# A three-layer decoder kernel: half of the tokens normalised by ScalarE, casts moved, and a product split in PSUM

**Trace summary.** How to read it: one execution, slowest core, us unless ns; L and a number is a source line. 1 busy time by engine, 2 the same in 40 slices (tenths; PEclk the granted TensorE clock), 3 DMA queues, 4 the chain that set the end, 5 groups by cost and what they waited for, 6 DMA issues and landing times.

```text
span 175.9 us, 2648 instructions
## 1 busy us (share of the span) xinstructions
PE 153.6 (87%) x867; PEld 107.7 (61%) x867; DVE 118.5 (67%) x285; ACT 90.0 (51%) x183; POOL 84.3 (48%) x128
## 2 busy tenths in 40 slices
PE   7998956877938999999998889999999999999750
PEld 2776943534525568685875666777687877777330
DVE  0385599995696210705457996999764799998973
ACT  2355735951320245246398765666456556665731
POOL 8508719949999400000025507555504765555400
PEclk9999999855555555569999999999999999999997
DMA  5689255000000000003302422431070233431022
GB/s 151 171 230 348 74 237 156 0 0 0 4 0 0 0 4 0 0 11 128 113 15 61 156 70 60 132 112 54 28 221 26 95 141 118 123 124 34 2 60 60
DMA packets 9433, 14.59 MB, mean 83 GB/s; under 512 B 1566, under 2 KB 4398, under 8 KB 9164
## 3 DMA queue, kind: packets, MB, share of 16 engines
q1 hardware_dynamic: 9132, 13.90, 25.3%
q10 hardware_dynamic: 288, 0.52, 1.0%
HBM read 13.84 MB, written 0.59 MB: 82 GB/s over the span
## 4 chain that ended last, share of the span: by engine, by line
PE 63%; DVE 16%; issue 11%; POOL 5%; DMA 2%; ACT 2%; DVEq 0%; POOLq 0%
PE bank L621 6%; PE bank L623 6%; PE bank L622 6%; PE bank L632 5%; POOL ek L779 5%; PE bank L634 3%; PE bank L633 3%; PE bank L516 3%; PE bank L490 3%; DVE xb L845 2%; PE bank L322 2%; PE bank L315 2%; PE bank L503 2%; PE bank L474 2%; DMA pT<-comb_d 2%
## 5 line engine op out<-in xcount | busy, mean ns | idle before, releaser
L779 POOL TENSOR_TENSOR ek<-ek,pT 128x512 f32<-128x512 f32 x30 | 40.1, 1338 | 66.1 <-ACT ek L1066 66.1
L1034 DVE TENSOR_TENSOR alo<-late,stacks 128x512 fp32r<-128x512 f32 x34 | 39.0, 1147 | 0.8 <-ACT stacks L1066 0.7
L1029 DVE SCALAR_TENSOR_TENSOR late<-bank,b_sb,ek 128x512 f32<-128x512 f32 x34 | 25.5, 750 | 12.3 <-POOL ek L779 5.8
L1066 ACT ACTIVATE ek<-bank,b_sb 128x512 f32<-128x512 f32 x34 | 23.3, 685 | 13.5 <-PE bank L623 13.5
L1066 ACT ACTIVATE stacks<-late 128x512 fp32r<-128x512 f32 x34 | 21.4, 630 | 15.1 <-DVE late L1029 15.0
L621 PE MATMUL bank<-x2hi,w1hi 128*128 128x512 f32 x68 | 27.7, 407 | 1.4 <-DVE late L1029 1.4
L623 PE MATMUL bank<-x2hi,w1lo 128*128 128x512 f32 x68 | 26.8, 395 | 0.0
L622 PE MATMUL bank<-x2lo,w1hi 128*128 128x512 f32 x68 | 26.7, 393 | 0.0
L1066 ACT ACTIVATE pT<-bank 128x308 f32<-128x308 f32 (+1 forms) x32 | 7.4, 302 | 20.6 <-PE bank L503 20.6
L632 PE MATMUL bank<-stacks,w2hi 128*128 128x512 f32 x34 | 15.1, 444 | 2.6 <-DVE alo L1034 2.5
L621 PEld LDWEIGHTS bank<-x2hi,w1hi 128*128 128x128 f32 x68 | 12.8, 188 | 6.8 <-DVE late L1029 2.7
(11 more groups left out here) (182 smaller groups left out, 276.7 us busy)
## 6 DMA issues: line engine op xcount, KB each, us to landing
pT<-comb_d SPq DMA_DIRECT2D x30, 256.0 KB, 3.3
early<-w1T_d SPq DMA_DIRECT2D x1, 1536.0 KB, 6.2
late<-w2T_d SPq DMA_DIRECT2D x1, 1088.0 KB, 4.9
early<-w1T_d SPq DMA_DIRECT2D x1, 640.0 KB, 5.4
early<-xT_d ACTq DMA_DIRECT2D x2, 256.0 KB, 4.5
x_sb<-x_d SPq DMA_DIRECT2D x1, 512.0 KB, 8.6
out_d<-y SPq DMA_DIRECT2D x4, 128.0 KB, 1.8
wA_sb<-wA_d SPq DMA_DIRECT2D x1, 256.0 KB, 4.0
```

Source lines behind the costliest of these rows:

```text
L779: pool.tensor_tensor(gl[:, n % 2, :], gl[:, n % 2, :], comb_bc[:, s, e % UPL, :], ALU.mult).then_inc(S["gc_ready"], 1)
L1029: dve.scalar_tensor_tensor(out=a[:, n % 2, :], in0=bank[2 + n % 2][:], scalar=b1_sb[:, u, 0:1], in1=gl[:, n % 2, :], op0=add_, op1=mul_).t ...
L1034: dve.tensor_tensor(alo[:, n % R, :], a[:, n % 2, :], ahi[:, n % R, :].bitcast(F32), sub_)\
L1066: return nc.scalar.activation(out, in_, f, **kw)
```

**Timings so far.**

- median of 3 runs: 178.17 us (175.91 to 179.33)
- the profiled execution: 177.64 us
- its span, first to last instruction: 175.9 us
- mean granted TensorE clock: 0.867
- PE busy: 153.6 us, 87% of the span
- PEld busy: 107.7 us, 61%
- DVE busy: 118.5 us, 67%
- ACT busy: 90.0 us, 51%
- POOL busy: 84.3 us, 48%
- DMA: 14.59 MB, mean 83 GB/s

**Computes.**

```
x = layernorm(x + linear_attention(x))
logits = where(allowed, q k^T / sqrt(8), -1e10)      # 16 heads of 8
x = layernorm(x + softmax(logits) v Wo + bo)
comb = top-3 of softmax(x gate_w^T), made to sum to 1
h = x fc1_w^T + fc1_b;   xh, g = halves of h
a = gelu(g) * xh * mult                              # 17 blocks of 128: 15 experts, 2 shared
y = sum over blocks of comb * (a fc2_w^T + fc2_b)    # shared blocks with weight 1
out = layernorm(x + y)
```

**Change tried.** Both norms of the masked half are applied by ACT (`Identity` with a scale and a bias for each token) in place of DVE. The bias, minus mean times rstd, is made by one new DVE operation for the four tiles (`negated_means`). The second norm's statistics move up in DVE's list, to just behind `maxima(8)`, and the x2 split to behind `maxima(13)`. The high part of the router's weights and the copy `identr` go from DVE to ACT, the low part to POOL. On PE `x2_transposes(0)` moves to behind `scores_T(2)` and `router(0)` to behind the second `max_transposes`; `comb_transposes(0)` goes ahead of `scores_T(14)`. POOL no longer multiplies w2 by `mult`; it makes `x1b` first, then `glo`, `y2`, `w1lo`, a smaller memset, `w2lo`. ACT copies `w2hi` in four parts between the probabilities. In the feed-forward part `act_product` writes its result back into h's bank, `ahi` is ACT's copy from there times `mult`, and `alo` is DVE's product from there times `mult` minus `ahi`. There are three banks for h in place of two, and one comes free when `alo` is made. `oraw` lies in another buffer and waits for other readers.

```diff
+        nmr = sb("nmr", [P, 2, NT])
...
-        oraw = early[:, 2048:2048 + B * G * NS].rearrange("p (b g n) -> p b g n", b=B, g=G)
+        oraw = hisk[:].rearrange("p g n -> p (g n)").bitcast(F32).rearrange("p (b g n) -> p b g n", b=B, g=G)
...
-        a = eq
...
-        X2BANK = [1, 7]
-        LGBANK = [0, 6]
+        X2BANK = [5, 7]
+        LGBANK = [0, 7]
+        GBANK = [0, 1]
+        HBANK = [2, 3, 6]
...
+        def tiles_of(tensor, k0):
+            return tensor[:].rearrange("p (b k) -> p b k", b=B)[:, :, k0:k0 + 2]
+        def mean_of(tensor, k0):
+            return tensor[:].rearrange("p (b k) s -> p b k s", b=B)[:, :, k0:k0 + 2, 0]
+        def var_of(tensor, k0):
+            return tensor[:].rearrange("p (b k) s -> p b k s", b=B)[:, :, k0:k0 + 2, 1]
...
+                if b == 0 and u == 2:
+                    pe.wait_ge(S["x2lo_ready"], 1)
...
-            for n in range(0, 8, 2):
-                scores_T(n)
-                if n < 6:
-                    scores(10 + n)
-                if n == 4:
-                    pv(0, 0)
-                    pv(0, 1)
+            scores_T(0)
+            scores(10)
+            scores_T(2)
+            x2_transposes(0, 0)
+            x2_transposes(0, 1)
+            scores(12)
+            scores_T(4)
+            scores(14)
+            pv(0, 0)
+            pv(0, 1)
+            scores_T(6)
             max_transposes(1)
             pe.wait_ge(S["m_ready"], 32)
-            x2_transposes(0, 0)
-            x2_transposes(0, 1)
+            router(0)
             scores_T(8)
             pv(0, 2)
             pv(0, 3)
             scores_T(10)
             den_bc(0)
-            router(0)
             scores_T(12)
             pv(1, 0)
             pv(1, 1)
+            comb_transposes(0)
             scores_T(14)
-            comb_transposes(0)
             wo_x(0)
             pv(1, 2)
             pv(1, 3)
             den_bc(1)
...
-                    bk = bank[2 * part + n % 2]
-                    if n >= 2:
-                        pe.wait_ge(S["gelu_done" if part == 0 else "a_ready"], n - 1)
+                    if part == 0:
+                        bk = bank[GBANK[n % 2]]
+                        if n >= 2:
+                            pe.wait_ge(S["gelu_done"], n - 1)
+                    else:
+                        bk = bank[HBANK[n % 3]]
+                        if n >= 3:
+                            pe.wait_ge(S["alo_ready"], n - 2)
...
-                    r = nc.tensor.transpose(bank[6 + s][:, k * P:(k + 1) * P], yT[:, s, k * P:(k + 1) * P], ident[:])
+                    r = nc.tensor.transpose(bank[7 - s][:, k * P:(k + 1) * P], yT[:, s, k * P:(k + 1) * P], ident[:])
...
-            pool.wait_ge(S["ld_w2"], 16)
-            pool.wait_ge(S["ld_small"], 48)
-            for u in range(U):
-                pool.tensor_tensor(w2_sb[:, u, :], w2_sb[:, u, :], mult_sb[:, u:u + 1].broadcast_to([P, D]), ALU.mult)\
-                    .then_inc(S["w2m_ready"], 1)
-            for u in range(6):
-                w1lo_stage(u)
-            for t in (0, 1, 4, 5):
-                pool.wait_ge(S["cb_ready"], 1)
-                pool.wait_ge(S["x1_ready"], POS[t] + 1)
-                pool.tensor_tensor(y2[:, t, :], x1[:, t, :], cb[:, t // TPB, :], ALU.add).then_inc(S["y2a_ready"], 1)
             for n, t in enumerate((2, 3, 6, 7)):
                 pool.wait_ge(S["x1_ready"], POS[t] + 1)
                 pool.tensor_tensor(x1b[:, t, :], x1[:, t, :], bo_bc[:, 2, :], ALU.add).then_inc(S["x1b_ready"], 1)
-            for u in range(6, U):
+            pool.wait_ge(S["g_hi"], 1)
+            pool.tensor_tensor(glo[:], gate_sb[:], ghi[:].bitcast(F32), ALU.subtract).then_inc(S["g_lo"], 1)
+            for n, t in enumerate((0, 1, 4, 5)):
+                pool.wait_ge(S["cb_ready"], 1)
+                pool.wait_ge(S["x1a_ready"], n + 1)
+                pool.tensor_tensor(y2[:, t, :], x1[:, t, :], cb[:, t // TPB, :], ALU.add).then_inc(S["y2a_ready"], 1)
+            for u in range(U):
                 w1lo_stage(u)
             pool.wait_ge(S["w1lo_ready"], U)
-            pool.memset(on[:], 0.0).then_inc(S["c_on0"], 1)
+            pool.memset(on[:, :, :, 0:QB0], 0.0).then_inc(S["c_on0"], 1)
...
+            def negated_means(k, mv_, rs, n):
+                dve.wait_ge(S["rstd_ready" if k == 0 else "rstd2_ready"], n)
+                dve.scalar_tensor_tensor(out=tiles_of(nmr[:, k, :], 0), in0=mean_of(mv_, 0), scalar=-1.0, in1=tiles_of(rs, 0),
+                                         op0=mul_, op1=mul_).then_inc(S["nmr_ready"], 1)
...
+                if g == 2:
+                    negated_means(0, mv, rstd, 2)
...
                 maxima(n)
-                if n == 4:
-                    dve.wait_ge(S["ld_gate"], 16)
-                    dve.wait_ge(S["c_gate0"], 1)
-                    dve.tensor_copy(ghi[:], gate_sb[:]).then_inc(S["g_hi"], 1)
-                    dve.wait_ge(S["g_hi"], 1)
-                    dve.tensor_tensor(glo[:], gate_sb[:], ghi[:].bitcast(F32), sub_).then_inc(S["g_lo"], 1)
-                    dve.tensor_copy(identr[:], ident[:]).then_inc(S["c_ident16"], 1)
             maxima_split(0, 0)
             maxima(8)
-            first_apply(1)
+            dve.wait_ge(S["y2a_ready"], 4)
+            second_norm((0, 1, 4, 5), 0)
+            negated_means(1, mv2, rstd2, 1)
             maxima_split(0, 1)
             for n in range(9, 16):
                 maxima(n)
-                if n == XN:
-                    dve.wait_ge(S["y2a_ready"], 4)
-                    second_norm((0, 1, 4, 5), 0)
-                if n == XN + 1:
-                    second_apply((0, 1, 4, 5), 1)
+                if n == 13:
+                    x2_split(0)
             maxima_split(1, 0)
-            if XD == 0:
-                x2_split(0)
             maxima_split(1, 1)
-            if XD == 1:
-                x2_split(0)
...
-                if n == 0:
-                    dve.wait_ge(S["w2lo_ready"], U)
-                if n >= 2:
-                    dve.wait_ge(S["alo_ready"], n - 1)
-                dve.scalar_tensor_tensor(out=a[:, n % 2, :], in0=bank[2 + n % 2][:], scalar=b1_sb[:, u, 0:1],
+                dve.scalar_tensor_tensor(out=bank[HBANK[n % 3]][:], in0=bank[HBANK[n % 3]][:], scalar=b1_sb[:, u, 0:1],
                                          in1=gl[:, n % 2, :], op0=add_, op1=mul_).then_inc(S["a_ready"], 1)
             def act_lo(n):
                 dve.wait_ge(S["ahi_ready"], n + 1)
-                dve.tensor_tensor(alo[:, n % R, :], a[:, n % 2, :], ahi[:, n % R, :].bitcast(F32), sub_)\
-                    .then_inc(S["alo_ready"], 1)
+                dve.scalar_tensor_tensor(out=alo[:, n % R, :], in0=bank[HBANK[n % 3]][:], scalar=mult_sb[:, n % U:n % U + 1],
+                                         in1=ahi[:, n % R, :].bitcast(F32), op0=mul_, op1=sub_).then_inc(S["alo_ready"], 1)
...
+                    A(identr[:], ident[:], ACT.Copy).then_inc(S["c_ident16"], 1)
...
-                act.wait_ge(S["w1lo_ready"], U)
+                act.wait_ge(S["qs_ready"], G)
...
+            def w2hi_stage(u0, u1):
+                A(w2hi[:, u0:u1, :], w2_sb[:, u0:u1, :], ACT.Copy).then_inc(S["w2hi_ready"], 1)
+            act.wait_ge(S["nmr_ready"], 1)
+            for t in (0, 1, 4, 5):
+                A(x1[:, t, :], y[:, t, :], ACT.Identity, scale=rstd[:, t:t + 1], bias=nmr[:, 0, t:t + 1]).then_inc(S["x1a_ready"], 1)
+            act.wait_ge(S["ld_gate"], 16)
+            act.wait_ge(S["c_gate0"], 1)
+            A(ghi[:], gate_sb[:], ACT.Copy).then_inc(S["g_hi"], 1)
             act.wait_ge(S["ld_w1a"], 16)
             for k in range(3):
                 A(w1hi[:, 4 * k:4 * k + 4, :], w1_sb[:, 4 * k:4 * k + 4, :], ACT.Copy).then_inc(S["w1hi_ready"], 1)
             act.wait_ge(S["ld_w1b"], 16)
             A(w1hi[:, WA:U, :], w1_sb[:, WA:U, :], ACT.Copy).then_inc(S["w1hi_ready"], 1)
-            for k, (u0, u1) in enumerate(((0, 4), (4, 8), (8, WA), (WA, U))):
-                act.wait_ge(S["w2m_ready"], u1)
-                A(w2hi[:, u0:u1, :], w2_sb[:, u0:u1, :], ACT.Copy).then_inc(S["w2hi_ready"], 1)
+            act.wait_ge(S["mv2_ready"], 4)
+            rsqrt(var_of(mv2, 0), tiles_of(lnv2, 0), tiles_of(rstd2, 0), 1, ("lnv2_done", "rstd2_ready"))
+            act.wait_ge(S["ld_w2"], 16)
+            w2hi_stage(0, 4)
+            act.wait_ge(S["nmr_ready"], 2)
+            for t in (0, 1, 4, 5):
+                A(x2[:, t, :], y2[:, t, :], ACT.Identity, scale=rstd2[:, t:t + 1], bias=nmr[:, 1, t:t + 1]).then_inc(S["x2_ready"], 1)
             for n in range(16):
                 probabilities(n)
-                if n == XI:
-                    act.wait_ge(S["mv2_ready"], 4)
-                    rsqrt(var_of(mv2, 0), tiles_of(lnv2, 0), tiles_of(rstd2, 0), 1, ("lnv2_done", "rstd2_ready"))
-                if n == XF:
+                if n == 1:
+                    w2hi_stage(4, 8)
+                if n == 3:
```

(18 more changed lines are left out.)

12 lines of the change are left out of this document (4 added, 8 removed).

**Forecast.** It took waits among PE, DVE and ACT, including DVE work no score needs, then nearly PE's own pace in the items, as the bound. +1.6 - 3.9 + 0 - 2.3 = -4.6 gave a 173.4 us median, range 170.8 to 176.8.

**After the run.** New time over old: 0.959, so faster.

The changed kernel took 169.8 us (median of 4 runs, 169.7 to 173.38) against 178.75 us (175.91 to 179.49) of the kernel before, run beside it: ratio 0.959 [0.949, 0.970]. Run again with the first experiments it took 170.18 us, ratio 0.956 [0.951, 0.962]. Each ratio compares, of either kernel, only the runs within 1.5% of its fastest, so it need not be the quotient of the medians. The execution profiled first took 173.38 us, above its median; so a second profile of the same program, of 170.46 us, is shown with it ("the second profile"). The two differ in when the clock came back, and that turns out to be the main reading of this case.

A forecast was written before the change was run, and what follows sets the result against it.

The forecast's parts named there:

- Part one: Stretch up to the first scores_T: casts, norm and small-operation terms together make it 1.6 us longer.
- +0.4 and +0.2: Before the first scores_T: +0.4 us for x1b on POOL beside the first four applications, +0.2 us for the negated means.
- The largest addend: Before the first scores_T: the first split's four small DVE operations run beside w1lo, +2.2 us, bounds 0 and 3.3.
- The casts (-1.5): Before the first scores_T: router weight casts leave DVE, saving 1.5 us, bounds 1.0 and 1.6.
- The +0.3 for the second norm's statistics: Behind maxima(8): statistics and second negated means beside w1lo, mostly covered by PE's transposes, +0.3 us, bounds 0 and 1.0.
- Part two: From the first scores_T to wo_x(0): PE loses waits, x2_transposes and router move; 3.9 us shorter.
- its largest addend: Between the first scores_T and wo_x(0): PE's 3.22 us wait for the second norm's application vanishes as ACT applies it.
- Part three: From wo_x(0) to the first item: same work and same clock return, 0 us, bounds -0.7 and +3.0.
- the rival on the clock: Around wo_x(0): the clock comes back later, up to 3 us more, 175 to 176.5 us; chance 0.11.
- Part four: Feed-forward items: shorter alo leaves PE's 2.09 us pace as bound and shortens the end; 2.3 us less.
- (b): Feed-forward stage gains nothing, the longer bank hold taking what alo gives; 175.3 to 176 us, chance 0.16.
- (d): Feed-forward items: alo still stands behind POOL's multiply, so items take 2.81 us; 190 us, chance 0.04.

The follow-up runs named there:

- old_order: Changed kernel with x2_transposes, the x2 split and the router back in their old places in PE's list; 172.76 us, ratio 0.973.
- w1lo_late: Changed kernel with POOL's w1lo held until the first four small operations of the maxima are done; 168.04 us, ratio 0.944.
- casts_on_dve: Changed kernel with the casts of the router's weight and unit matrix back on VectorE between maxima(4) and maxima(5); 171.82 us, ratio 0.961.
- x2_on_dve: Changed kernel with the second norm applied by VectorE again, behind maxima(11), without the second negated means; 170.99 us, ratio 0.960.
- two_banks: Changed kernel with two banks for h in place of three, each still held until alo; 204.53 us, ratio 1.150.
- dense_router: dense_two with 7 more unread products, 3 ahead of the router and 4 within it; 166.21 us, ratio 0.926.
- dense_two: w1lo_late with two or three unread 128x512 bf16 products behind every group of scores, transposed scores and probability products, 51 in all; 167.17 us, ratio 0.942.
- dense_thin: dense_router with one unread product in place of two behind each group, 40 in all; 175.76 us, ratio 0.986.

**Why the prediction was right, and where it was off.**

The sign and the range held; the time was 3.6 us below the forecast, and most of that is one term, the clock.

**Part one, +1.6.** 43.93 - 42.18 = +1.75 in the second profile, +0.81 in the first; that one of them comes so near is partly luck. The first scores alone came 1.05 us later, at 31.57, than in the kernel before:

```profile
30.52 0.45 PE L450 MATMUL bank<-stacks 32*128 32x154 f32 x4 [1.32 <-DVE stacks L878]
```

Of the +0.4 and +0.2 taken for this the rows give 0.29 us (1.41 instead of 1.12 for the four applications) and 0.16 us (the first negated means). The rest goes with the early stretch at the lower clock, which the sum does not have; in old_order's profile, where the clock stayed up there, the first scores came at 30.87. From the first scores to the first `scores_T` it is +0.70 in the second profile and 0 in the first, where the clock fell later; +1.0 was taken. The largest addend, 2.2 us for the small operations beside `w1lo`, is shown by w1lo_late: 2.23. By the Trainium skill (SBUF — State Buffer, Who interferes with whom) each would stand behind a whole subtraction, 2.8 us; the rows agree with its picture, as each takes 0.67 to 0.77 us where a subtraction takes 11.67 / 17 = 0.69, but 2.2 was the better sum, because a small operation's own 0.1 us is contained in it. The casts (-1.5) stand by the 1.82 us of casts_on_dve. The +0.3 for the second norm's statistics measured nothing: the second negated means took 0.55 us, not 0.19, but ended at 43.01, where PE's transposes ended too, and the wait ahead of `scores_T(0)` is as long as it was.

**Part two, -3.9.** In the first profile, where the clock was down for this whole stretch as before, it is 29.92 - 33.97 = -4.05. The sum was right, the reason given for its largest addend only half. I put the 3.22 us down to ScalarE's application, and did not follow my own reading that `w1lo` now runs without a break from about 36 us: it ends at 47.8, and behind that VectorE would have been fast enough (x2_on_dve). "Removing the multiply of w2 from POOL is worth nothing by itself" stands by the rows, though untested.

**Part three, 0, bounds -0.7 to +3.0**, is the term that was mis-sized. I let the clock come back where it had before, and took the lower bound from `wo_x(0)` alone. In the second profile it came back before `wo_x(0)`, 0.9 us behind the `den_bc(0)` products (66.12 to 68.38); by their times most executions of the changed kernel are of this kind. Part three is then 6.13 - 6.93 = -0.80, and part two, of which 2.8 us ran at full speed, -5.84: together 2.7 us below the sum. In the first profile the same `den_bc(0)` products (65.19 to 67.45) brought no return, the clock came back later than I had assumed, and part three is 8.20 - 6.93 = +1.27. Its time, 173.38 against the forecast of 173.0 for a profile, is near only because this is made up for by part one, +0.81 where I had +1.6. So the forecast hit the rarer of two cases, and by luck; the rival on the clock had only the worse direction in it. That the order of PE's list moves the return is measured (old_order, 3 us); by what, I cannot say.

**Part four, -2.3.** 83.52 - 85.84 = -2.32. Items 23 to 33: 20.83 - 21.84 = -1.0, as said. The end: from item 33 to the last fc2 product 5.86 instead of 6.41 us, -0.55 (said: -0.6). The first ten items take 27.0 us as before: the new wait for the banks is there, 1.12, 0.26 and 1.59 us (0.27, 0.95 and 0.19 before), more than the 0.7 us once or twice that I named, and is paid back, as said. Rivals (b) and (d) are refuted by these rows and by the 743 ns of `alo`; that the hold was no idle worry, two_banks shows.

By the Trainium skill (ScalarE: Activation LUTs, Rules for kernel authors), additions and multiplications belong on VectorE, and the sum was 174.7. Four applications take 1.65 us on ScalarE and 1.84 on VectorE here; x2_on_dve does not come out faster, so no run bears the rule out in this place.

**The signs.** `alo` at 0.74 us, items 2.08 us apart, no wait ahead of scores(14) and small operations of over 0.6 us came as said. The first item, said for 80.8 us, is at 81.11 in the first profile and 78.19 in the second.

**Left open.** What decides in a single execution whether the clock returns at 69 or at 73 to 77 us; and why dense_router's runs spread. The best version without unread products is w1lo_late, 168.04 us.

**What to carry to other kernels.**

Before work that moves between engines is costed, follow what it moves on the engines behind it, and beside which neighbours these then run: here an x1 that came earlier took the pause out of POOL's `w1lo`. That cured one wait (`w1lo` out of the norm's way) and made another (`w1lo` over the split), and a single wait put back gave 2 us. With one operand in PSUM `alo` no longer stood behind GpSimd (743 ns instead of 1178); the price is how long the bank is held, and that can be worked out from one item's times. Where a stage runs at the lower clock without idle time, its length is set by when the clock returns, so give that term a bound on both sides, and take a second profile before explaining a difference of 2%.

**What the runs showed of the hardware.**

TensorE's clock fell to the lower level and stayed there for 34 to 44 us. In the second profile PE was busy for 11.00 of 11 us from 45 to 56 and for 10.00 of 10 from 56 to 66 at that level, mostly with products of 32 rows or 32 columns. Filling most of its waits did not keep the clock up; two unread products of 128 rows and 512 columns behind each group did, for all but 10 us (dense_two) or throughout (dense_router's profile), where one did not (dense_thin). The 51 of dense_two cost no time that these runs can tell. A product of 128x512 took DVE 758 ns with its result in PSUM and 750 with it in SBUF. Four operations of 16 elements on VectorE take 0.42 us alone and 2.65 us beside GpSimd's subtractions.
